# Adjacency loads in two halves further down the DMA queue, and one more head turned by DMA

**Profiler page.** The page is one execution under the profiler, slowest core; times in us unless marked ns, Lnnn a source line. Parts: engine busy times, 40 slices in busy tenths (PEclk is TensorE's granted clock), DMA queues, the critical chain, the costliest instruction groups (busy, mean ns, idle before and its releaser), DMA issues.

```text
span 440.7 us, 8443 instructions
## 1 busy us (share of the span) xinstructions
PE 421.0 (96%) x3584; PEld 352.9 (80%) x3584; DVE 380.7 (86%) x431; ACT 378.8 (86%) x306; POOL 0.7 (0%) x6
## 2 busy tenths in 40 slices
PE   7889988799999999999999998999998899999997
PEld 6544435699888989888989887989887788988896
DVE  3997489899999999999989899998989979999820
ACT  5466799899999999999898999898999889899610
POOL 0000000000000000000000000000000000000000
PEclk9999999899999999999999999999999999999999
DMA  8600659999999999999999999999999999999950
GB/s 266 237 0 3 271 159 156 271 169 217 180 232 205 194 231 196 248 207 219 186 227 211 234 188 233 208 225 191 216 198 240 186 217 187 241 206 194 198 103 12
DMA packets 230742, 85.53 MB, mean 194 GB/s; under 512 B 221601, under 2 KB 227745, under 8 KB 228017
## 3 DMA queue, kind: packets, MB, share of 16 engines
q1 hardware_dynamic: 230560, 84.98, 94.4%
q10 hardware_dynamic: 144, 0.01, 0.0%
HBM read 27.27 MB, written 2.13 MB: 67 GB/s over the span
## 4 chain that ended last, share of the span: by engine, by line
PE 80%; DMA 7%; DVE 6%; ACT 5%; SPq 1%; issue 0%
PE f_ps L345 71%; DMA wt<-rows 5%; PE tp L324 4%; PE tp L312 4%; DMA wt<-in_x_dram 2%; ACT ht L431 2%; ACT e L451 1%; ACT e L443 1%; PE f_ps L288 1%; DVE ht L616 1%; DVE stats L561 1%; SPq L211 1%; ACT rows L467 1%; DVE e L600 1%; DVE e L644 1%; DVE adj_sb L592 1%
## 5 line engine op out<-in xcount | busy, mean ns | idle before, releaser
L345 PE MATMUL f_ps<-ht,wt 128*128 128x256 f16 x3072 | 340.1, 273 | 7.8 <-DMA wt<-rows 5.5
L345 PEld LDWEIGHTS f_ps<-ht,wt 128*128 128x128 f16 x3072 | 300.9, 98 | 45.2 <-issue 4.2
L644 DVE CUSTOM_DVE_ANT_0 e<-e,adj_sb 128x2048 f32<-128x2048 f32 x64 | 146.2, 2284 | 4.6 <-ACT e L443 1.9
L664 DVE SCALAR_TENSOR_TENSOR rows<-e,rows 128x2048 f16<-128x2048 f32 x53 | 121.4, 2291 | 16.4 <-ACT rows L467 15.6
L451 ACT ACTIVATE e<-e,neg_max 128x2048 f32<-128x2048 f32 x64 | 127.5, 1992 | 1.2 <-DVE neg_max L644 1.2
L443 ACT ACTIVATE e<-dst_rows,src_col 128x2048 f32<-128x2048 f32 x64 | 127.5, 1992 | 0.6 <-DMA dst_rows<-dst_dram 0.6
L467 ACT ACTIVATE rows<-e 128x2048 f16<-128x2048 f32 x38 | 72.6, 1912 | 2.7 <-DMA wt<-rows 1.4
L312 PE MATMUL tp<-adj_sb,rows 128*128 128x512 f16 x192 | 43.3, 379 | 6.1 <-DVE ht L616 5.2
L312 PEld LDWEIGHTS tp<-adj_sb,rows 128*128 128x128 f16 x192 | 17.9, 98 | 30.0 <-DVE ht L616 8.7
L684 DVE SCALAR_TENSOR_TENSOR x_out<-f_ps,row_inv,x_out 128x256 f32<-128x256 f32 x64 | 30.6, 478 | 12.1 <-PE f_ps L345 11.8
L459 ACT ACTIVATE wt<-tp 128x1024 f16<-128x1024 f32 x22 | 21.3, 1018 | 19.7 <-PE tp L324 19.7
(11 more groups left out here) (52 smaller groups left out, 69.1 us busy)
## 6 DMA issues: line engine op xcount, KB each, us to landing
adj_sb<-in_adj_dram SPq DMA_DIRECT2D x16, 1024.0 KB, 6.4
dst_rows<-dst_dram SPq DMA_DIRECT2D x4, 1024.0 KB, 7.9
x_out<-in_x_dram SPq DMA_DIRECT2D x16, 128.0 KB, 3.0
out_dram<-x_out SPq DMA_DIRECT2D x16, 128.0 KB, 2.7
wt<-rows SPq DMA_TRANSPOSE x106, 4.9
wt<-in_x_dram SPq DMA_DIRECT2D x3, 512.0 KB, 8.6
e<-in_L_gnn_W_dram SPq DMA_DIRECT2D x2, 512.0 KB, 5.6
rows<-in_L_gnn_a_dram SPq DMA_DIRECT2D x1, 1024.0 KB, 11.4
```

The costliest lines, as they stand in the source:

```text
L345: last = pe.matmul(f_ps[:, h, 0:D], weights(t, h)[:, w_part, c, :], ht[:, ht_part, c, h * D:(h + 1) * D], start=(c == 0 and w_part == ht_p ...
L644: nc.vector.tensor_tensor_reduce(e[:, h, :], e[:, h, :], adj_sb[:, t % 2, :], -1.0, FLT_MAX, ALU.add, ALU.min, neg_max[:, h:h + 1]).then_i ...
L664: nc.vector.scalar_tensor_tensor(rows16[:, u, 1], e[:, h, :], W_SCALE, rows16[:, u, 0], ALU.mult, ALU.subtract).then_inc(lo_of_rows[u], 1)
```

**Starting point.**

| | before |
|---|---|
| time, median of 3 (range) | 443.69 us (441.95 to 443.95) |
| the profiled execution: time, span | 442.51 us, 440.7 us |
| TensorE busy | 421.0 us (96%) |
| VectorE busy | 380.7 us (86%) |
| ScalarE busy | 378.8 us (86%) |
| SyncE's DMA queue, share of 16 engines | 94.4% |
| SyncE's turns waiting for TensorE's sums | 54.5 us in 28 waits |
| adjacency loads | 16 of 1024 KB, median 6.4 us from issue to landing |
| DMA transposes | 106, median 4.9 us from issue to landing |

**Reference program.**

```python
h = jnp.maximum(_layernorm(x, axis=-1), 0.0)
ht = (h @ W).reshape(N, N_HEADS, N_HIDDEN).transpose(1, 0, 2)
src = jnp.einsum('hnd,hd->hn', ht, a_src)
dst = jnp.einsum('hnd,hd->hn', ht, a_dst)
e = jax.nn.leaky_relu(src[:, :, None] + dst[:, None, :], SLOPE) + adj_mat[None]
att = jax.nn.softmax(e, axis=-1)
h_prime = jnp.einsum('hij,hjd->hid', att, ht)
x = x + h_prime.mean(axis=0)
```

**Modification.** The load of a tile's adjacency is split by columns into two transfers of half the size. Tile t+1's two halves are issued in tile t: the first ahead of head 0's turn (and behind the turn of the earlier tile's head 3, where there is one), the second behind head 0's turn and the store. Before, the whole load stood behind head 2's turn of the tile earlier. VectorE's wait counts both halves. In tile 15, head 3 joins those that are turned by DMA.

```diff
     def by_rows(t, h):
-        return h < HEADS - 1 or t % 3 == 2
+        return h < HEADS - 1 or (t % 3 == 2 or t == TILES - 1)
...
             def load_adj(t):
+                for half in range(2):
+                    load_adj_half(t, half)
+
+            def load_adj_half(t, half):
+                cols = slice(N // 2 * half, N // 2 * (half + 1))
                 wait(sp, max_done, HEADS * (t - 1))
-                sp.dma_start(adj_sb[:, t % 2, :], adj[bass.ts(t, P), :]).then_inc(adj_in[t % 2], 16)
+                sp.dma_start(adj_sb[:, t % 2, cols], adj[bass.ts(t, P), cols]).then_inc(adj_in[t % 2], 16)
...
             for t in range(TILES):
                 if t > 0 and by_rows(t - 1, HEADS - 1):
                     turn(t - 1, HEADS - 1)
+                if t > 0 and t + 1 < TILES:
+                    load_adj_half(t + 1, 0)
                 turn(t, 0)
                 if t >= 2:
                     store(t - 2)
+                if t > 0 and t + 1 < TILES:
+                    load_adj_half(t + 1, 1)
                 turn(t, 1)
...
                 turn(t, 2)
-                if t + 2 < TILES:
-                    load_adj(t + 2)
...
                 if h == 0:
-                    dve.wait_ge(adj_in[t % 2], 16 * (t // 2 + 1))
+                    dve.wait_ge(adj_in[t % 2], 32 * (t // 2 + 1))
```

**Predicted.** TensorE's weighted sums were taken to set the pace, with VectorE almost as full. 443.7 us less 1.75 us at the tail and 2.5 us of gaps gave about 439.5 us; predicted 439.6 us, range 436.4 to 443.8 us.

**Effect.** The edit cost 1.6% of the run time.

The changed kernel takes 450.25 us (448.62 to 452.22, 6 runs) against 443.43 us (441.95 to 444.76, 6 runs) for the kernel before: a ratio of 1.0162, 95% interval 1.0128 to 1.0197. It is slower.

What follows compares the result with a forecast made beforehand.

Steps and rivals of the forecast that it cites:

- Half to two thirds of TensorE's 5.5 us of waits for turned weights will come back.: Steady part: with head 3's turn first and only half a load ahead of the next turn, 2.5 to 3 us return.
- The load that was taken for the cause: Whole adjacency load at 331.15 us, four transposes behind it taking 13.44 us, while TensorE waits for one of 6.78 us.
- VectorE may wait 1.5 us in each of five tiles, near 449 us; row slots that come free sooner will pay for most of it.: Next tile's scores: late second half adds 7.5 us, less 1.75 us, mostly paid by transposes finishing sooner; chance of slower 0.12.
- The way to slower: Second half lands near 345 to 348 us, VectorE starts scores at 346.11 us; ends near 449 us; chance of slower 0.12.
- the payment: Transposes that finish sooner free their row slots sooner, making up for most of VectorE's added 7.5 us of waits.
- The last tile's head 3 by DMA saves nearly all of 1.75 us.: End of kernel: 16 TensorE transposes, 1.75 us on the chain ahead of the last three heads, go; nearly all is saved.

**Why the prediction was wrong.**

The prediction was 439.6 us; the kernel took 450.25 us, and went the other way.

**The main cause** is the place of the adjacency's second half: behind head 0's turn and the store, in front of head 1's turn. With that half alone moved ahead of head 0's turn, the kernel took 445.05 us (ratio 1.0039 to the kernel before, against 1.0162). It acts in two ways. The half lands after VectorE wants it: VectorE's wait for the adjacency rose from 1.6 to 18.6 us. With both halves ahead of head 0's turn and the wait alone put back, on a load of 4 KB at the old place of the second half, the kernel took 447.77 us (1.0098). And its transfer stands among the turns: with all transfers left in place but VectorE freed of the wait, it still took 447.97 us (1.0117). The intervals of these two (1.0062 to 1.0134 and 1.0067 to 1.0167) overlap both that of the changed kernel and that of the one with the half moved (1.0008 to 1.0071), so the whole is shown, and the shares are not.

**"Half to two thirds of TensorE's 5.5 us of waits for turned weights will come back."** This step failed: they rose to 12.0 us in 13 waits, and with both halves ahead of head 0's turn, so that the turn of head 3 still goes before the load, they were 5.7 us in 5: nothing came back. The load that was taken for the cause was not what held up the turn that TensorE waited for. In the kernel before it was issued at 331.15 us and had landed at 337.0 us, before that turn's transpose of 6.78 us was issued at 341.44 us; and of the 13.44 us of the four transposes behind the load, 4.7 us were the queue's own waits for TensorE's sums. During such a wait a load moves at no cost to the turn: behind each of the eleven adjacency loads from 153 us on, the queue of the kernel before waited 1.8 to 4.3 us for a sum ahead of the next transpose. Behind the second halves at their new place that wait was 1.0 us at most, so the turn behind them was held up: in tile 3, head 0's turn ended 0.3 us later than before (140.9 against 140.6 us), head 1's turn 2.5 us later. That the lost wait is what lengthened the turns is read from these traces; no run took it apart further. The sum of the queue's waits for TensorE's sums is no measure of its slack: it was 54.5 us before, 43.4 us after, and 35.7 us without the second halves, where the queue waited for rows that were not yet written instead. What is shown is how little slack there was: without the second halves the kernel took 433.11 us and TensorE never waited for a turn. The Trainium skill, page "DMA: Bandwidth & Descriptors", section "Queues, rings and completion order", says that each DMA engine takes its descriptors in ring order; the trace is in line with it, as the turn behind the half took 6.3 us beyond its wait for a sum, against 4.8 us for one with no adjacency load right ahead.

**"VectorE may wait 1.5 us in each of five tiles, near 449 us; row slots that come free sooner will pay for most of it."** The way to slower was the right one, but the chance given to it, 0.12, was far too low, and the payment did not come. That its time came near the measured one was in part luck: the waits grew by 17.0 us and not by 7.5 us, and the transfer among the turns was not counted. The waits were up to 5.1 us long, and in eight tiles beside the one wait of before. ScalarE had waited only 1.4 us for row slots before, so no more was to be had there. VectorE's wait for ScalarE's rows did fall, from 15.6 to 7.0 us, half as much as the 17.0 us that were added; ScalarE's wait for the row extremes rose from 1.2 to 14.1 us.

**"The last tile's head 3 by DMA saves nearly all of 1.75 us."** As a piece of TensorE's chain this was right: with that part alone, TensorE's last stretch took 75.28 us instead of 77.03 us, without a gap. The timed ratio did not show it: 0.9999 (0.9962 to 1.0037), where all of 1.75 us would be 0.9961. In the changed kernel the turns came so late that TensorE waited for them again at the end (0.30 us, then 0.57 us).

**What stays open:** both halves ahead of head 0's turn were still 0.4% slower than the kernel before (1.0008 to 1.0071), while both at the old place were not (1.0003). The two places differ only where a head 3 is turned by DMA, and the intervals overlap; why the one should be worse was not tried. TensorE's clock is a candidate: the ten executions with both halves ahead of head 0's turn had a mean granted clock of 0.985 to 0.992, those of the kernel before beside them 0.992 to 1.000, and those with both halves at the old place 0.988 to 0.996. In the run with the 4 KB load it was 0.984 to 0.996, so part of what is put down to the wait there may be the clock.

**What to carry to other kernels.**

When a load moves within one queue, write down for each place what the queue is doing there: a load just ahead of an item that waits for something else can ride for free, and one in front of an item that is ready delays it and all behind it. Then compare the new landing time with the first read by the consumer, and treat a margin below the load's own landing time (a median of 4.7 us for a half here) as a wait to come. Look at what a long row of the queue is made of: of the 13.44 us behind the load here, 4.7 us were waits for TensorE. A queue that shows only 5.5 us of waits at the busiest engine may still have little slack: dropping some of its transfers for a trial tells at once (here 433.11 us against 450.25 us).

**What the runs showed of the hardware that was not expected.**

A transfer of 4 KB that VectorE had to wait for cost far more than its bytes: it landed 2.0 us after its issue in the median, yet put 9.1 us of waits on VectorE, since it is issued only after the turn ahead of it is through the queue. Splitting a 1024 KB load into two of 512 KB at the same place cost nothing measurable (1.0003, 0.9970 to 1.0036), though its median time to landing went from 6.4 us for the whole to 5.3 us for each half.

A wait of TensorE could cost more than its own length. With both halves ahead of head 0's turn, a wait of 2.21 us was followed by a head's sum of 7.07 us where the others take 5.40 us: the granted clock was at its lower level, 1.2 GHz, for more than 3 us of it (0.50 from 281.7 to 284.9 us). The run with the 4 KB load shows the same behind waits of 2.94 and 1.98 us. The changed kernel, profiled, had 15 waits for turns, the longest of 1.90 us, and its granted clock was 1.00 from 82 to 440 us.
